# Token-to-feature turns by DMA, the router beside an expert pair, and reordered engine programs, in a small audio tower

**Profile.** How to read it: one execution, slowest core, us unless ns; L and a number is a source line. 1 busy time by engine, 2 the same in 40 slices (tenths; PEclk the granted TensorE clock), 3 DMA queues, 4 the chain that set the end, 5 groups by cost and what they waited for, 6 DMA issues and landing times. The chain is left out here.

```text
span 824.0 us, 19033 instructions
## 1 busy us (share of the span) xinstructions
PE 749.2 (91%) x6292; PEld 665.5 (81%) x6292; DVE 688.5 (84%) x2711; ACT 555.0 (67%) x1348; POOL 316.9 (38%) x664
## 2 busy tenths in 40 slices
PE   4387899999999999999999999999999999998865
PEld 2276788888988888888988888888898888887654
DVE  1278999999999999899999999999999999998641
ACT  4346576777776777677777777676777777756653
POOL 3113444344444334333444434334444434433321
PEclk9999999999999999999999999999999999999995
DMA  3200001100010011110011011110011001000000
GB/s 97 73 2 16 16 16 26 25 23 19 20 26 22 19 26 25 26 25 18 19 25 25 16 25 25 25 27 20 17 24 25 20 22 26 20 20 21 20 15 14
DMA packets 45996, 19.98 MB, mean 24 GB/s; under 512 B 35848, under 2 KB 45440, under 8 KB 45898
## 3 DMA queue, kind: packets, MB, share of 16 engines
q1 hardware_dynamic: 45898, 18.77, 9.4%
HBM read 6.32 MB, written 6.14 MB: 15 GB/s over the span
## 5 line engine op out<-in xcount | busy, mean ns | idle before, releaser
L761 PE MATMUL bank_x<-expert_h,y_s 128*125 128x384 f16 x1024 | 211.8, 329 | 6.6 <-DVE h L1088 6.6
L419 POOL TENSOR_SCALAR var_eps<-moments 125x2 f32<-125x2 f32 x128 | 30.5, 238 | 388.2 <-issue 319.0
L761 PEld LDWEIGHTS bank_x<-expert_h,y_s 128*125 128x125 f16 x1024 | 132.4, 137 | 33.2 <-DVE h L1088 13.1
L1083 DVE SCALAR_TENSOR_TENSOR h<-bank_x,mix_w,h 125x192 f32<-125x192 f32 x256 | 93.9, 407 | 3.4 <-PE bank_x L761 1.7
L423 POOL TENSOR_TENSOR rdev<-var_eps,minus_half 125x2 f32<-125x2 f32 x128 | 91.9, 718 | 10.8 <-POOL var_eps L419 0.2
L1088 DVE SCALAR_TENSOR_TENSOR h<-bank_x,mix_w,h 125x192 f32<-125x192 f32 x256 | 93.9, 408 | 0.0
L1057 DVE BATCH_NORM_STATS2 stats<-h 125x6 f32<-125x192 f32 x256 | 79.4, 352 | 6.7 <-ACT h L632 2.4
L761 PE MATMUL bank_x<-expert_h,y_g 97*125 97x384 f16 x256 | 84.3, 329 | 0.0
L768 PE MATMUL bank_c<-y_s,w_h 128*128 128x250 f16 x512 | 74.9, 275 | 4.1 <-ACT units_h L667 2.7
L768 PEld LDWEIGHTS bank_c<-y_s,w_h 128*128 128x128 f16 x512 | 50.6, 104 | 13.2 <-ACT units_h L667 3.7
L1070 DVE TENSOR_SCALAR y<-h,moments,rdev 125x192 f32<-125x192 f32 x128 | 50.6, 436 | 5.0 <-POOL rdev L423 4.0
(11 more groups left out here) (218 smaller groups left out, 2242.0 us busy)
## 6 DMA issues: line engine op xcount, KB each, us to landing
out<-out_sb SPq DMA_DIRECT2D x32, 187.5 KB
frame_sb<-in_x SPq DMA_DIRECT2D x32, 97.7 KB
xn_t<-xn_tok SPq DMA_TRANSPOSE x64, 2.4
expert_f<-in_expert_w SPq DMA_DIRECT2D x1, 768.0 KB
expert_f<-in_expert_w SPq DMA_DIRECT2D x1, 582.0 KB
w_sb<-in_w SPq DMA_DIRECT2D x1, 384.0 KB
w_f<-in_w SPq DMA_DIRECT2D x1, 256.0 KB
w_f<-in_w SPq DMA_DIRECT2D x1, 210.0 KB
```

Of the source, the lines that this page charges most:

```text
L761: last = pe.matmul(out_ap, a_, w_, start=(n == 0), stop=(n == len(five) - 1))
L1083: dve.scalar_tensor_tensor(h2[xp][:, t, :], bank_x[t][0:T, 0:C], mix_w[xp][:, t, 2 * pair:2 * pair + 1], so_far[:, t, :], ALU.mult, ALU.ad ...
```

**Timings so far.**

| | before |
|---|---|
| time, median of 3 runs | 824.57 us (824.45 to 824.83) |
| profiled execution: its time, its span | 825.84 us, 824.0 us |
| TensorE matmul (PE), weight load (PEld) busy | 749.2 us (91%), 665.5 us (81%) |
| VectorE (DVE) busy | 688.5 us (84%) |
| ScalarE (ACT) busy | 555.0 us (67%) |
| GpSimd (POOL) busy | 316.9 us (38%) |
| DMA queue of SyncE: 45898 packets, 18.77 MB | 9.4% of 16 engines' span |
| mean granted TensorE clock | 0.987 |

**Computes.**

```python
h = log_mel_dct_projection(x)                    # frames of 100 samples, (32, 250, 192)

# layer 0: the first 64 tokens are queries, the others keys and values
y0 = ln(h); q, k = y0[:, :64], y0[:, 64:]
h = h + concat(reshape(transpose(softmax(q @ k.T / 4) @ k)) @ proj_w.T + proj_b, k)
y1 = ln(h)                                       # mixture of experts, best 2 of 8
p = softmax(y1 @ router_w.T + router_b); top, ids = top_k(p, 2)
y = einsum('bsh,edh->bsed', y1, expert_w) + expert_b
h = h + sum_k(top / sum(top) * y[ids])

# layer 1: the norm of the attention is over a whole clip
y2 = ln(h); xn = (y2 - mean(y2)) * rsqrt(var(y2) + eps)     # mean, var over (tokens, features)
h = h + softmax((xn @ Wq.T) @ (xn @ Wk.T).T) @ (xn @ Wv.T)
y3 = ln(h)                                       # one expert per token
route = softmax((y3 @ enc_w + enc_b) @ sw_w + sw_b)
hid = gelu(y3 @ w1 + b1) * onehot(argmax(route))
h = h + (hid @ w2 + onehot @ b2) * max(route)
```

**Patch.** y1 and y3 are split into high and low f16 parts while they are token-major (`high_tokens` on ScalarE, `low_tokens` on VectorE), and four DMA transposes each bring the parts to features. The router's eight columns are appended to the expert weights and computed in the same five matmuls as the last pair, which now comes first (`ORDER`). The one-hot is f16 and turned by f16 matmuls; the two halves of the clip mean are added on GpSimd, so that one matmul is left of two, into another bank. Expert weights are split at the end of step 0, both parts by VectorE; two load groups are issued one step later, and loads with a bias row are cut at a multiple of 16 rows. Every engine's step has its stages in another order, some with the clip of the step before or after (`shifted`), and VectorE has other work between dependent small instructions.

```diff
+LOW, HIGH_TAIL, ONES, HIGH = 0, C, 2 * KA, 2 * KA + KB
+TOK = HIGH + KA
...
-        y1_s = [sb(f"y1_s{i}", [128, 3, TOKENS], F16) for i in range(2)]
-        y1_g = [sb(f"y1_g{i}", [128, TOKENS], F16) for i in range(2)]
+        y1_tok = sb("y1_tok", [128, 2, TOK], F16)
+        y1_t = [sb(f"y1_t{i}", [128, 2, 4, 128], F16) for i in range(2)]
...
-            "experts": weights(router_f, router_w, KG) + weights(expert_f, expert_w, KG),
+            "experts": (weights(expert_f[:, :, EXPERTS * C:], router_w, KG)
+                        + weights(expert_f[:, :, 0:EXPERTS * C], expert_w, KG)),
...
+        ORDER = (3, 0, 1, 2)
...
 # SyncE
+            def to_features(tok, feat, landed):
+
+                for t in range(2):
+                    sp.dma_start_transpose(feat[:, t, 0:2, :], tok[:, t, LOW:ONES]).then_inc(landed, 16)
+                    sp.dma_start_transpose(feat[:, t, 2:4, :], tok[:, t, HIGH_TAIL:TOK]).then_inc(landed, 16)
...
+                if b_late is not None:
+
+                    sp.wait_ge(ac_y1, b_late + 1)
+                    sp.wait_ge(ve_y1s, b_late + 1)
+                    if old(b_late, 2):
+
+                        sp.wait_ge(pe_expert, 8 * (b_late - 1))
+                    to_features(y1_tok, y1_t[b_late % 2], s_y1[b_late % 2])
...
 # ScalarE
+            def high_tokens(y, tok, landed, b):
+
+                if old(b, 1):
+
+                    act.wait_ge(landed[(b - 1) % 2], 64 * ((b - 1) // 2 + 1))
+                act.activation(tok[0:T, :, HIGH:TOK], y[:, :, 0:KA], ACT.Copy)
+                return act.activation(tok[0:T, :, HIGH_TAIL:ONES], y[:, :, KA:C], ACT.Copy)
...
 # TensorE
-                token_major(bank_x[g % 2][0:T, 0:PAIR], y1_s[xp], y1_g[xp], expert_h,
-                            slice(pair * PAIR, (pair + 1) * PAIR), half(t)).then_inc(pe_expert, 1)
+                at = ORDER[pair] * PAIR
+                cols = slice(at, at + PAIR + (EXPERTS if pair == 0 else 0))
+                token_major(bank_x[g % 2][0:T, 0:cols.stop - cols.start], y1_t[x_ % 2], expert_h,
+                            cols, t).then_inc(pe_expert, 1)
...
-                if c is not None:
-
-                    pe.wait_ge(ve_y1, c + 1)
-                    if e is not None and old(e, 1):
-                        pe.wait_ge(ac_gelu, 2 * e)
-                    split_transposes(bank_c, y1).then_inc(pe_y1t, 1)
...
-                    pe.wait_ge(ve_y1s, c + 1)
-                    for t in range(2):
-                        last = token_major(bank_c[0:T, t * EXPERTS:(t + 1) * EXPERTS], y1_s[cp], y1_g[cp],
-                                           router_h, slice(0, EXPERTS), half(t))
-                    last.then_inc(pe_router, 1)
...
+                if x_ is not None:
+
+                    pe.wait_ge(s_y1[x_ % 2], 64 * (x_ // 2 + 1))
+                    experts(x_, xp, 0)
+                    experts(x_, xp, 1)
...
 # VectorE
-            def low_parts(bank, parts):
-
-                dve.tensor_tensor(parts[:, 2, :], bank[:, 0:TOKENS], parts[:, 0, :], ALU.subtract)
-                return dve.tensor_tensor(parts[0:KB, 1, :], bank[KB:128, TOKENS:2 * TOKENS],
-                                         parts[KB:128, 1, :], ALU.subtract)
...
+            def low_tokens(y, tok):
+
+                dve.tensor_tensor(tok[0:T, :, LOW:KA], y[:, :, 0:KA], tok[0:T, :, HIGH:TOK], ALU.subtract)
+                return dve.tensor_tensor(tok[0:T, :, KA:C], y[:, :, KA:C], tok[0:T, :, HIGH_TAIL:ONES],
+                                         ALU.subtract)
...
+                if b is not None:
+                    aggregate(1, b)
                 if x_ is not None:
-                    combine(x_, xp, 1)
+                    combine_first(x_, xp, 1)
+                    combine_second(x_, xp, 1)
+                if l is not None:
+                    aggregate(0, l)
...
+                if first(j, 0):
+
+                    dve.wait_ge(s_load["experts"], LOADED["experts"])
+                    high_weights(expert_f, expert_h, EXPERT_SCALE).then_inc(ve_high, 1)
+                    dve.wait_ge(ve_high, 1)
+                    low_weights(expert_f, expert_h, EXPERT_SCALE, True)
```

More of the change, by code:

```diff
@@ L205, in tower @@
         y3 = sb("y3", [T, 2, C])
-        y3_s = sb("y3_s", [128, 3, TOKENS], F16)
-        y3_g = sb("y3_g", [128, TOKENS], F16)
+        y3_tok = sb("y3_tok", [128, 2, TOK], F16)
+        y3_t = [sb(f"y3_t{i}", [128, 2, 4, 128], F16) for i in range(2)]
         best = sb("best", [T, 2, 8])
@@ L214, in tower @@
         route_prob = sb("route_prob", [T, 2])
-        hot = sb("hot", [T, 2, KM])
+        hot = sb("hot", [T, 2, KM], F16)
+        ident_h = sb("ident_h", [128, 128], F16)
         hot_t = sb("hot_t", [KM, TOKENS], F16)
@@ L246, in tower @@
         s_embed = sem("s_embed")
+        s_y1 = [sem(f"s_y1{i}") for i in range(2)]
+        s_y3 = [sem(f"s_y3{i}") for i in range(2)]
         s_xn = [sem(f"s_xn{i}") for i in range(2)]
@@ L274, in tower @@
         ve_moments = [sem(f"ve_moments{k}") for k in range(4)]
-        ve_own = sem("ve_own")
+        ve_bn = [sem(f"ve_bn{k}") for k in range(4)]
+        ve_scaled, ve_prob, ve_rsum_b, ve_rsum_d = (
+            sem(n) for n in ("ve_scaled", "ve_prob", "ve_rsum_b", "ve_rsum_d"))
+        ve_top_found, ve_top_index, ve_best_found, ve_best_index = (
+            sem(n) for n in ("ve_top_found", "ve_top_index", "ve_best_found", "ve_best_index"))
         po_shift = {k: sem(f"po_shift{k}") for k in (0, 2)}
         po_rdev = [sem(f"po_rdev{k}") for k in range(4)]
-        po_h1, po_h3, po_y2_var, po_clip_rdev, po_units, po_own = (
-            sem(n) for n in ("po_h1", "po_h3", "po_y2_var", "po_clip_rdev", "po_units", "po_own"))
+        po_eps = [sem(f"po_eps{k}") for k in range(4)]
+        po_offset = {k: sem(f"po_offset{k}") for k in (0, 2)}
+        po_h1, po_h3, po_y2_var, po_clip_rdev, po_units, po_clip_pow, po_scaled_var = (
+            sem(n) for n in ("po_h1", "po_h3", "po_y2_var", "po_clip_rdev", "po_units", "po_clip_pow",
+                             "po_scaled_var"))
         block = ctx.enter_context(nc.Block())
@@ L302, in settled, with shifted @@
             eng.nop(nofuse=True)
[L304 to L308, removed]
         def old(b, back):
             return not isinstance(b, int) or b >= back
+        def shifted(j, stage, by):
+            b = j - STAGES[stage] - by
+            return (b if 0 <= b < CLIPS else None), b % 2
         def first(j, n):
@@ L376, in step @@
[L376 to L382, removed]
-                    for t in range(2):
-                        sp.dma_start_transpose(xn_t[n % 2][:, t, :, :], xn_tok[:, t, :]).then_inc(s_xn[n % 2], 16)
+                if first(j, 2):
+                    for group in ("values", "switch"):
+                        for dst, src in LOADS[group]:
+                            sp.dma_start(dst, src).then_inc(s_load[group], 16)
@@ new lines, in step @@
+                if n_late is not None:
+                    sp.wait_ge(ac_xn, n_late + 1)
+                    sp.wait_ge(ve_xn, n_late + 1)
+                    if old(n_late, 2):
+                        sp.wait_ge(pe_values, n_late - 1)
+                    for t in range(2):
+                        sp.dma_start_transpose(xn_t[n_late % 2][:, t, :, :], xn_tok[:, t, :]).then_inc(s_xn[n_late % 2], 16)
+                if b_late is not None:
[4 more added lines that the diff above has]
+                    to_features(y1_tok, y1_t[b_late % 2], s_y1[b_late % 2])
@@ new lines, in step @@
+                if e is not None:
+                    sp.wait_ge(ac_y3, e + 1)
+                    sp.wait_ge(ve_y3s, e + 1)
+                    if old(e, 2):
+                        sp.wait_ge(pe_hidden, 2 * e - 2)
+                        sp.wait_ge(ac_mask, e - 1)
+                    to_features(y3_tok, y3_t[e % 2], s_y3[e % 2])
+                if o is not None:
+                    sp.wait_ge(ve_out, o + 1)
+                    dst = out_tokens[o]
+                    sp.dma_start(dst, out_sb[o % 2][:, :, :]).then_inc(s_stored[o % 2], 16)
@@ L409, in _ @@
             pool.memset(xn_tok[:, :, :], 0.0)
-            for g in (y1_g[0], y1_g[1], y3_g):
-                pool.memset(g[:, :], 0.0)
+            for g in (y1_tok, y3_tok):
+                pool.memset(g[:, :, :], 0.0)
             pool.memset(neg_top[:, :], 0.0).then_inc(s_ones, 1)
@@ L442, in step @@
                 bp, dp = ((par + STAGES[s]) % 2 for s in "BD")
-                own = pool_own_before(j)
+                b_early, bp_early = shifted(j, "B", -1)
                 if d is not None:
@@ L464, in step @@
                         pool.wait_ge(ac_y0, l)
[L465 to L483, removed]
+                    one_pass_layernorm(0, l)
                 if e is not None:
@@ L497, in step @@
                     layernorm(3, d)
-                    own = own + 1
-                    pool.wait_ge(po_own, own)
-                    power_minus_half(3)
```

(246 more changed lines are left out.)

404 lines of the change are left out of this document (139 added, 265 removed).

**Estimate beforehand.** VectorE was to replace TensorE as the bound, with 21.0 us plus remaining gaps, 21.6 us per clip: 1.15 us less, times 32, gives 37 us less, so 787 us, range 764 to 815 us.

**Effect.** The edit cost 10.5% of the run time.

The changed kernel takes 911.66 us (median of 4 runs, 907.24 to 914.25), against 824.6 us before: a ratio of 1.105, 95% interval 1.1002 to 1.1098. It is 87 us slower, where 37 us less were forecast.

What follows compares the result with a forecast made beforehand.

Steps and rivals of the forecast that it cites:

- the bound of the new step: Mid-run, per clip: TensorE needs about 20.6 us, so VectorE bounds with 21.0 us plus remaining gaps, taken as 21.6 us.
- The rival: Ten DMA turns per clip on one queue land late; first expert pair waits 1.8 us per clip, about 845 us; slower 0.12.
- TensorE's saving: Turns of y1 and y3 and the router's own ten matmuls leave TensorE: about 1.5 us per clip, from 22.1 us.
- The aggregation's idle time: VectorE's 2.3 us idle per four clips, 0.6 us per clip, mostly goes as other work stands between the two steps.

**Why the prediction was wrong.**

The forecast was 787 us, from a clip's step that was to fall from 22.75 to 21.6 us; measured were 911.66 us. The main cause is SyncE's queue. It issues in order, spends about 1.25 us on each transpose instruction, and the change gives it ten per clip where it had two. The eight new ones take 10.2 us and stand between the low parts of y1 and the next clip's frame load and xn turn, on which TensorE's step begins. This loop sets the step: 25.59 us on average from 202.45 to 739.76 us, where the frame loads of the kernel before stand 23.05 us apart (206.50 to 690.61). The 2.5 us more, times 32, are 81 us, against 87 us measured. With the same blocks moved by six transposes per clip instead of ten the kernel took 802.24 us, and with four, in a single run, 787.87 us. The loop closes through VectorE's new order, in which y1's norm stands behind the additions to h3 (h after the second attention), and these wait for TensorE's work on xn; no run changed that order, so its share stays open.

**The step that failed: the bound of the new step.** The forecast compared TensorE's work (20.6 us) with VectorE's (21.0 us plus gaps) and took the larger. It left out the queue, and the loop through it. (Its step before was also 0.3 us short: it counted 22.75 us from a window of 91 us, in which there are a little less than four steps.) The price was there to read in the trace of the kernel before, on its own timeline of SyncE, where xn's two turns take 2.48 us:

```profile
483.18 0.47 SPq L362 DMA_DIRECT2D frame_sb<-in_x  x1
...
503.65 2.48 SPq L384 DMA_TRANSPOSE xn_t<-xn_tok  x2
506.18 0.47 SPq L362 DMA_DIRECT2D frame_sb<-in_x  x1
519.53 0.28 SPq L375 DMA_DIRECT2D out<-out_sb  x1
```

Ten such turns are 12.4 us, with the store and the load over 13 us of 23: not full, but in one block and on the way from one clip's y1 to the next clip's start.

**The rival was named and mispriced.** The forecast did say that turns on one queue could land late, at 845 us with a chance of 0.12. It took 1.8 us of waiting per clip without a row for it, and placed the wait at the first expert pair. The runs show the largest wait elsewhere: 49.0 us in all at the frames, 18.3 at xn, and 13.1 at the expert pairs. When the frames were loaded a step earlier, their wait fell to 0.9 us and xn's rose from 18.3 to 70.8, with the time at 909.23 us.

**TensorE's saving was right.** About 1.5 us per clip was to leave it, from 22.1 to 20.6 us. Windows over whole steps (us; PE, PEld, DVE, ACT, POOL busy, granted clock, DMA share, GB/s), first one of the kernel before:

```profile
460.19:483.18 22.99, 22.38 (x198) 20.31 (x196) 21.08 (x85) 16.75 (x42) 9.73 (x20) 1.00 0.10 23
```

Two of the changed kernel:

```profile
435.96:460.01 24.05, 21.43 (x178) 18.45 (x177) 19.75 (x86) 15.57 (x42) 9.55 (x21) 1.00 0.29 44
460.01:486.30 26.29, 22.93 (x178) 19.82 (x177) 19.68 (x86) 15.60 (x42) 9.54 (x21) 0.94 0.24 40
```

One with a single transpose per clip for y1 and a single one for y3:

```profile
506.13:527.52 21.39, 20.84 (x178) 18.63 (x177) 19.70 (x86) 15.72 (x42) 9.69 (x21) 1.00 0.31 49
```

TensorE's busy time falls from 22.38 to 20.84 us, 1.54 us less. In the changed kernel it is 21.43 us of a step of 24.05 at the full clock: there too it has less to do than before, and spends the time that this frees waiting.

**VectorE was misjudged in a way that the result hides.** It was to become the bound with 21.0 us of work. It is busy for 19.7 us per step in the changed kernel and in the one freed of the loop, and TensorE stays the bound. Over the whole run of the changed kernel its busy time fell by 40 us (688.5 to 648.5), but the sum of its instructions' durations (count times mean over the groups) by only 18 us (821 to 803). So the larger part of the fall is that more of them overlap; that this comes from the other work between dependent ones is likely, but not shown. The aggregation's idle time went as said (2.3 to 0.6 us in 91 us). That the freed kernel comes to 787.87 us, beside the forecast 787, is in part luck: its step fell by 1.65 us (23.05 to 21.40), which is 53 us over 32 clips, while its run after the last frame load is 11 us longer (641.6 to 786.1 against 690.6 to 824.0).

**The clock added to it.** Windows of the changed kernel, columns as above:

```profile
524.50:528.80 4.30, 2.06 (x16) 1.35 (x15) 3.54 (x21) 0.00 (x0) 1.47 (x4) 1.00 0.60 83
528.80:533.00 4.20, 4.20 (x29) 3.74 (x27) 1.32 (x4) 2.12 (x3) 0.84 (x3) 0.59 0.00 0
```

TensorE was busy for only 2.06 of 4.30 us, waiting for the queue's transfers, and the granted clock of the next 4.2 us averaged 0.59, most of them at 1.2 GHz instead of 2.4. The work from the one-hot's turn to the third expert pair took 3.84 us (528.89 to 532.73); in the step before, at the full clock, it took 2.19 us (504.88 to 507.07). So a drop costs 1.65 us, inside the loop. Not every step has one. Of the 21 steps from 202.45 to 739.76 us ten have a mean clock of 0.88 to 0.94 and last 26.6 us on average; the other eleven, at 1.00, last 24.7 us, which is still 1.6 us more than the 23.05 before. By these numbers, as an estimate, the drops make up 0.9 of the 2.5 us, and the loop at the full clock the rest. With one transpose per clip for y1 and one for y3, the clock of each 100 us window from 200 to 700 us is 1.00. So the drops went with the waits; no run shows them apart.

The Trainium skill, "VectorE: DVE Perf Modes", section "The three transpose paths", gives 1309 ns for a 128x128 bf16 transpose by DMA against 390 ns on TensorE. It does not say which part of a DMA that is, and no run here turned 128x128 by DMA: at 128x256 f16 the trace has about 1.25 us of queue time and 2.4 us to landing, at 128x1024 it has 1.23 and 3.1 us. "Advanced Engine Details and Errata", section "X-Bar Transpose (TRN2)", also of the Trainium skill, says that transpose DMAs are as fast as regular ones. For the issue the trace does not agree: 1.25 us against 0.47 us for the store.

**What to carry to other kernels.**

SyncE's queue was here an engine with a program of its own: when work moves to DMA, add up the issuing engine's time per step from its own timeline, and follow what stands behind the new instructions in order. Count instructions before bytes, and lay data out so that one transpose moves all blocks; here the same blocks in four transposes per clip in place of ten turned 10.5% slower into 4.5% faster (one run; with six transposes, 2.6% faster). The largest wait in a list need not be the cause, since transfers behind one queue take turns at being the last.

**What was not expected of the hardware.**

A DMA transpose from SBUF to SBUF occupied the issuing queue for 1.23 to 1.27 us (medians), whether it turned 256, 384, 512 or 1024 f16 columns; single ones took up to 2.5 us. The landing of y1's and y3's turns grew, from 2.4 us at 256 columns to 3.1 us at 1024. In the changed kernel the DMA engines were busy for 23.5% of their span on average, and for 0.60 of the 4.3 us from 524.50.
